# Tokens of a row by patch column instead of by image, with the scan's result turned back on ScalarE

### What does this kernel compute?

```python
h = tok(x)          # per patch: projection 768 -> 64 + four shifted 16s, then layernorm (g, b)
# gated scan along the 196 patches of an image
g = clip(sigmoid(z @ Wg.T), 0.05, 0.95);  z = layernorm(h)
s = (1 - g * (1 - A)) * s_before + g * (z @ B.T + bias_h)
h = h + (s @ C.T + z @ D.T + bias_y) / sqrt(128)
h = h + ffn0(layernorm(h))
# recurrence along the 196 patches of an image, 256 states
r = relu(layernorm(h) @ W_ih.T + b_ih + b_hh + r_before @ W_hh.T)
h = h + r @ W_out.T + b_out
# eight experts, the one with the largest logit: relu(z @ W1[e] + b1[e]) @ W2[e] + b2[e]
h = h + experts(layernorm(h))
```

### What was edited?

Within a row the tokens are now laid out by patch column, with the 64 images inside. The padded rows yp get one column of 64 on each side, hr holds its two halves of the states one after the other, and the host lays out input and output to match. The scan still runs in image order: VectorE writes inp and ScalarE writes decay through a rearranged view, and ScalarE copies the scan's result back into column order (turn) before the y projection.

```diff
@@ order of the pieces
-    ["h3n", "scan", "project0a", "h4"],
+    ["scan", "project0a", "turn", "h3n", "h4"],
@@ buffers
-PADDED = B * (SIDE + 1)
+PADDED = ROW + 2 * B
+        hsj = sb("hsj", [P, ROW])
-        hr = [sb(f"hr{i}", [P, SIDE, 2, B]) for i in range(2)]
+        hr = [sb(f"hr{i}", [P, 2, SIDE, B]) for i in range(2)]
+        def by_column(half):
+            return half.rearrange("p (j b) -> p j b", b=B)
+        def by_image(row, c):
+            return row[:].rearrange("p (b j) -> p j b", j=SIDE)[
+                :, c * SIDE // 2:(c + 1) * SIDE // 2, :]
@@ shifted rows (SyncE)
-                        sp.dma_start(dst[64:80, 0:PADDED - 1], mine[80:96, 2:]).then_inc(s_in, 16)
-                        sp.dma_start(dst[80:96, :], mine[64:80, 0:PADDED]).then_inc(s_in, 16)
+                        sp.dma_start(dst[64:80, :], mine[80:96, 2 * B:]).then_inc(s_in, 16)
+                        sp.dma_start(dst[80:96, :], mine[64:80, 0:ROW]).then_inc(s_in, 16)
@@ y projection (TensorE)
-                    if c == 0:
-                        pe.wait_ge(scan_done, u.count(1, 1))
+                    pe.wait_ge(turned, u.count(2, c + 1))
                     pe.matmul(dst[:, 0:HALF], wattn[:, 2, :],
-                              hs[u.par][:, c * HALF:(c + 1) * HALF],
+                              hsj[:, c * HALF:(c + 1) * HALF],
@@ output projection (TensorE)
-                        states = hr[w.par][:, :, k, c * B // 2:(c + 1) * B // 2]\
-                            .rearrange("p j b -> p b j")
+                        states = hr[w.par][:, k, c * SIDE // 2:(c + 1) * SIDE // 2, :]
@@ input projection (TensorE)
-                inputs = z3f[:].rearrange("p (b j) -> p j b", j=SIDE)[:, steps[0]:steps[-1] + 1:2, :]
+                inputs = z3f[:].rearrange("p (j b) -> p j b", b=B)[:, steps[0]:steps[-1] + 1:2, :]
@@ ScalarE
-                    dst = yp[v_.par][64:128, 1:].rearrange("p (b j) -> p b j", j=SIDE + 1)[
-                        :, c * B // 2:(c + 1) * B // 2, 0:SIDE]
-                    nc.scalar.activation(dst, src[64:128, 0:HALF].rearrange(
-                        "p (b j) -> p b j", j=SIDE), ACT.Identity).then_inc(left[name], 1)
+                    nc.scalar.activation(yp[v_.par][64:128, B + c * HALF:B + (c + 1) * HALF],
+                                         src[64:128, 0:HALF], ACT.Identity)\
+                        .then_inc(left[name], 1)
-                    nc.scalar.activation(decay[:, cols], gate[:, cols], ACT.Identity, bias=1.0,
+                    nc.scalar.activation(by_image(decay, c), by_column(gate[:, cols]),
+                                         ACT.Identity, bias=1.0,
                                          scale=a_minus_1[:, 0:1]).then_inc(decayed, 1)
+                if name == "turn" and u.valid():
+                    for c in range(2):
+                        if c == 0:
+                            act.wait_ge(scan_done, u.count(1, 1))
+                            if not u.first():
+                                act.wait_ge(did["y"], u.count(2, 0))
+                        nc.scalar.activation(by_column(hsj[:, c * HALF:(c + 1) * HALF]),
+                                             by_image(hs[u.par], c),
+                                             ACT.Identity).then_inc(turned, 1)
                     nc.scalar.activation(
-                        hr[s.par][:, steps[0]:steps[-1] + 1:2, :, :],
+                        hr[s.par][:, :, steps[0]:steps[-1] + 1:2, :].rearrange(
+                            "p m j b -> p j m b"),
@@ VectorE
                     dve.scalar_tensor_tensor(
-                        tok[d.par][64:128, :].rearrange("p (b j) -> p b j", j=SIDE),
-                        own[:, :, 0:SIDE], vec[64:128, 0:1], other[:, :, 0:SIDE],
-                        ALU.add, ALU.add).then_inc(tok_done, 1)
+                        tok[d.par][64:128, :], yp[d.par][64:128, B:B + ROW], vec[64:128, 0:1],
+                        sh[d.par][64:128, :], ALU.add, ALU.add).then_inc(tok_done, 1)
-                    dve.scalar_tensor_tensor(inp[:, cols], turn_bank("inputs", c)[:, 0:HALF],
-                                             wv(V_BH), gate[:, cols], ALU.add, ALU.mult)\
-                        .then_inc(left["inputs"], 1)
+                    dve.scalar_tensor_tensor(by_image(inp, c),
+                                             by_column(turn_bank("inputs", c)[:, 0:HALF]),
+                                             wv(V_BH), by_column(gate[:, cols]),
+                                             ALU.add, ALU.mult).then_inc(left["inputs"], 1)
                     if not u.early():
-                        dve.wait_ge(did["y"], u.count(2, -2))
+                        dve.wait_ge(turned, u.count(2, -2))
                     dve.tensor_tensor_scan(hs[u.par][:], decay[:], inp[:], 0.0, ALU.mult, ALU.add)\
```

More of the change, by code:

```diff
@@ L212, in build @@
         minus_half = sb("minus_half", [P, TILES])
-        zeros = sb("zeros", [P, PADDED])
+        zeros = sb("zeros", [P, ROW])
         xs = [sb(f"xs{i}", [P, KC, ROW]) for i in range(2)]
-        yp = [sb(f"yp{i}", [P, 1 + PADDED]) for i in range(2)]
-        sh = [sb(f"sh{i}", [P, PADDED]) for i in range(2)]
+        yp = [sb(f"yp{i}", [P, PADDED]) for i in range(2)]
+        sh = [sb(f"sh{i}", [P, ROW]) for i in range(2)]
         tok = [sb(f"tok{i}", [P, ROW]) for i in range(2)]
@@ L298, in build @@
         kept = sem("kept")
-        clipped, decayed = sem("clipped"), sem("decayed")
+        clipped, decayed, turned = sem("clipped"), sem("decayed"), sem("turned")
         split_done = sem("split_done")
@@ L395, in piece @@
                         s_in = shifts_in[f.par]
-                        sp.dma_start(dst[64:80, 0:PADDED - 1], mine[80:96, 2:]).then_inc(s_in, 16)
-                        sp.dma_start(dst[80:96, :], mine[64:80, 0:PADDED]).then_inc(s_in, 16)
+                        sp.dma_start(dst[64:80, :], mine[80:96, 2 * B:]).then_inc(s_in, 16)
+                        sp.dma_start(dst[80:96, :], mine[64:80, 0:ROW]).then_inc(s_in, 16)
                         if f.first():
                             sp.wait_ge(left["project1"], nxt.count(1, 1))
-                        below = yp[nxt.par][112:128, 1:] if nxt.valid() else zeros[0:16, :]
+                        below = yp[nxt.par][112:128, B:B + ROW] if nxt.valid() else zeros[0:16, :]
                         sp.dma_start(dst[96:112, :], below).then_inc(s_in, 16)
@@ L408, in piece @@
                                 sp.wait_ge(tok_done, f.count(1, 0))
-                            sp.dma_start(sh[nxt.par][112:128, :], mine[96:112, 1:])\
+                            sp.dma_start(sh[nxt.par][112:128, :], mine[96:112, B:B + ROW])\
                                 .then_inc(shifts_in[nxt.par], 16)
@@ L994, in piece @@
                         dve.wait_ge(did["d"], d.count(2, -2))
-                    own = yp[d.par][64:128, 1:].rearrange("p (b j) -> p b j", j=SIDE + 1)
-                    other = sh[d.par][64:128, :].rearrange("p (b j) -> p b j", j=SIDE + 1)
                     dve.scalar_tensor_tensor(
-                        tok[d.par][64:128, :].rearrange("p (b j) -> p b j", j=SIDE),
-                        own[:, :, 0:SIDE], vec[64:128, 0:1], other[:, :, 0:SIDE],
-                        ALU.add, ALU.add).then_inc(tok_done, 1)
+                        tok[d.par][64:128, :], yp[d.par][64:128, B:B + ROW], vec[64:128, 0:1],
+                        sh[d.par][64:128, :], ALU.add, ALU.add).then_inc(tok_done, 1)
                 if name == "tok_stats" and d.valid():
@@ L1214, in patch_rows @@
 def patch_rows(x):
-    t = np.asarray(x).reshape(B, 3, SIDE, PATCH, SIDE, PATCH).transpose(2, 1, 3, 5, 0, 4)
+    t = np.asarray(x).reshape(B, 3, SIDE, PATCH, SIDE, PATCH).transpose(2, 1, 3, 5, 4, 0)
     return np.ascontiguousarray(t.reshape(SIDE, KC, P, ROW).transpose(0, 2, 1, 3))
@@ L1276 @@
     got = np.asarray(r.results[0]["out"])
-    got = got.reshape(SIDE, B, SIDE, P).transpose(1, 0, 2, 3)
+    got = got.reshape(SIDE, SIDE, B, P).transpose(2, 0, 1, 3)
     return np.ascontiguousarray(got.reshape(B, SIDE * SIDE, P))
```

### Where does the old version spend its time?

One profiled execution on the slowest core, in us unless ns is written; L12 is line 12 of the kernel. 1 busy time (PEld: TensorE's weight loads), 2 busy tenths in 40 slices (PEclk: granted clock), 3 DMA queues, 4 the chain that ended last, 5 costly groups with the idle time before them and its releaser, 6 DMA issues.

```text
span 971.6 us, 21581 instructions
## 1 busy us (share of the span) xinstructions
PE 821.3 (85%) x7340; PEld 533.7 (55%) x7340; DVE 565.7 (58%) x2388; ACT 449.2 (46%) x996; POOL 413.0 (43%) x494
## 2 busy tenths in 40 slices
PE   5668999999999799989999999797978728999950
PEld 2334555656565556555555556565654417887640
DVE  5144748585868376765758685858575533454320
ACT  1254546464545346453636463636442214555430
POOL 0042413435353424442435353535222433787784
PEclk9878999999999799998999999998999858999985
DMA  8733030505050504131040102010101149998820
GB/s 287 239 124 125 2 124 2 164 2 164 2 164 1 166 1 129 36 110 56 12 153 6 45 5 55 1 40 2 40 2 40 39 149 291 289 295 257 254 72 11
DMA packets 51239, 96.09 MB, mean 99 GB/s; under 512 B 7626, under 2 KB 29779, under 8 KB 51138
## 3 DMA queue, kind: packets, MB, share of 16 engines
q1 hardware_dynamic: 42274, 74.22, 24.4%
q0 software_dynamic: 8288, 19.49, 5.6%
q10 hardware_dynamic: 576, 1.07, 0.3%
HBM read 69.70 MB, written 22.52 MB: 95 GB/s over the span
## 4 chain that ended last, share of the span: by engine, by line
PE 56%; DVE 19%; issue 10%; POOL 10%; DMA 2%; ACT 2%; POOLq 0%; DVEq 0%; SPq 0%; ACTq 0%
PE rbank L597 11%; PE pbank L486 9%; PE bank L531 9%; PE rbank L580 8%; POOL out L894 7%; PE bank L474 6%; PE bank L507 4%; DVE stats_h L973 3%; DVE hs L1039 3%; PE bank L544 2%; DVE hparts L1128 2%; DVE hparts L1125 2%; PE rbank L583 2%; DVE zh L1064 2%; PE pbank L615 1%
## 5 line engine op out<-in xcount | busy, mean ns | idle before, releaser
L597 PEld LDWEIGHTS rbank<-hparts,whhp 128*128 128x128 bf16 x4680 | 168.5, 101 | 115.6 <-issue 63.0
L597 PE MATMUL rbank<-hparts,whhp 128*128 128x64 bf16 x4680 | 185.8, 197 | 46.1 <-DVE hparts L1125 30.6
L1125 DVE TENSOR_SCALAR hparts<-rbank 128x128 bf16<-128x128 f32 x196 | 56.5, 288 | 177.4 <-PE rbank L597 163.8
L486 PE MATMUL pbank<-xs,wtok 128*128 128x448 f32 x336 | 141.1, 563 | 9.8 <-DMA xs<-in_x 9.8
L877 POOL DMA_INDIRECT places<-zh,placeu x98 | 98.5, 1005 | 33.5 <-issue 33.5
L580 PE MATMUL rbank<-z3f,wih 128*128 128x256 f32 (+1 forms) x224 | 97.5, 569 | 1.2 <-ACT z3f L662 1.2
L486 PEld LDWEIGHTS pbank<-xs,wtok 128*128 128x128 f32 x336 | 62.2, 196 | 60.0 <-issue 60.0
L894 POOL DMA_INDIRECT out<-h,fid x84 | 82.2, 978 | 22.9 <-issue 19.9
L531 PE MATMUL bank<-hr,wout 128*128 128x448 f32 x112 | 90.7, 944 | 0.8 <-ACT hr L725 0.8
L831 POOL TENSOR_TENSOR scale_h<-veps_h,minus_half 128x7 f32<-128x7 f32 x28 | 41.7, 1489 | 106.5 <-DVE veps_h L985 106.5
L674 ACT ACTIVATE z<-h,shift_h,scale_h 128x128 f32<-128x128 f32 x196 | 78.4, 482 | 17.4 <-POOL shift_h L831 17.4
(11 more groups left out here) (144 smaller groups left out, 1433.3 us busy)
## 6 DMA issues: line engine op xcount, KB each, us to landing
xs<-in_x SPq DMA_DIRECT2D x28, 1344.0 KB, 10.5
xs<-places SPq DMA_DIRECT2D x56, 260.0 KB
xs<-in_experts SPq DMA_DIRECT2D x56, 258.0 KB
sh<-yp SPq DMA_DIRECT2D x40, 60.0 KB, 2.3
places<-zh,placeu POOLq DMA_INDIRECT x98, 3.1
out<-h,fid POOLq DMA_INDIRECT x84
places<-pad ACTq DMA_DIRECT2D x4, 260.0 KB, 3.8
places<-pad SPq DMA_DIRECT2D x4, 260.0 KB, 4.1
```

Of the source, the lines that this page charges most:

```text
L486: ins = pe.matmul(pbank[c][:, 0:HALF], wtok[:, k, :], xs[v_.par][:, k, c * HALF:(c + 1) * HALF], start=(k == 0), stop=(k == KC - 1))
L597: ins = pe.matmul(rbank[j % 2][:, base + m * B:base + (m + 1) * B], whhp[other][:, k, m, :], hparts[(j + 1) % 2][:, part, k, :], start=Fal ...
L1125: dve.tensor_scalar(parts[:, 0, :, :], sums, 0.0, None, ALU.max)\
```

### How fast was the old version?

| what | value |
|---|---|
| time, median of 3 | 973.91 us |
| span of the profiled execution | 971.6 us |
| TensorE matmul busy | 821.3 us (85%) |
| TensorE weight load busy | 533.7 us (55%) |
| VectorE busy | 565.7 us (58%) |
| ScalarE busy | 449.2 us (46%) |
| GpSimd busy | 413.0 us (43%) |

### Did it help?

The edit saved 5.9% of the run time.

The changed kernel takes 914.39 us (median of 4 runs, 912.57 to 918.58) against 973.51 us before: a ratio of 0.9407, 95% interval 0.9384 to 0.943, so 59.1 us less. The prediction was 912 us.

A forecast was written before the change was run, and what follows sets the result against it. The second layer's recurrence sets the pace, with TensorE the chain where pieces are long. 4.9 us gained less 0.5 us for the turn gives 4.4 us per row, 14 rows, 62 us: 974 - 62 = 912 us, range 895 to 936.

The forecast's parts named there:

- The gain is the contiguous reads: Output and input projections on TensorE: contiguous moving operands were to take about 6.0 us of work off each row.
- the sum: Whole kernel: 4.9 us gained less 0.5 us lost, net 4.4 us per row over 14 rows, 62 us.
- TensorE's 6.0 us per row: Both projections: TensorE loses about 6.0 us of work per row, of which 4.9 us was to end the row sooner.
- 3.1 of work: Output projection: two sets of four matmuls per row, each 3.08 us strided against 1.51 contiguous, about 3.1 us saved.
- counted at 2.3: Input projection, per row: 1.9 us from the 256-column sets, plus 0.4 counted of 1.0 us from the 192-column sets.
- VectorE takes over: From the scan on: VectorE is busy nearly without a break, its work shows between faster pieces; 5.4 us cut to 4.9.
- The price of the turn: Ahead of the y projection: two ScalarE activations of about 0.66 us each, counted as 0.5 us lost per row.
- its rival: ScalarE and VectorE slowed by stride like TensorE: turn, decay, inp twice as long, about 976 us; chance of slower 0.03.
- That the rest of the row swallows it: After the scan: the 1.01 us TensorE waits for VectorE soon after swallows most of the first turn activation.
- the 4.4 forecast: Every row: net gain of 4.4 us, counted for 14 rows alike.
- 62 us forecast: Whole kernel: 14 rows at 4.4 us net, taking 974 us to 912 us.

### Why was the prediction right, and which of its terms were off?

**The gain is the contiguous reads: right, and shown.** The main cause of the 59.1 us is that TensorE no longer reads the output and the input projection's moving operand with a stride. With only the output projection's read strided again the kernel took 954.2 us, with both strided 984.7 us: the two reads are worth 39.8 + 30.6 = 70.3 us, and everything else in the change costs about 10.5 us against the kernel before. A 448-column fp32 matmul lasts 589 ns contiguous and 944 ns with a stride; on the chain four took 1.59 and 3.08 us. The Trainium skill, "SBUF — State Buffer", in its note on cachelines in the section "Door 1: The DMA port swizzle", says that an access which crosses to a new 16-byte line pays, so that four fp32 elements are as far as one strides for free. The strides here, 14 elements (56 bytes) and more, lie beyond it, and at the full granted clock the trace agrees; no run here tried a short stride.

**At the lower clock the contiguous read gains nothing, and the sum did not have that.** The same set of four 256-column matmuls of the input projection, strided before and contiguous after, near the start of the run, where the granted clock was 0.50 (1.2 GHz) in both:

```profile
86.63 2.10 PE rbank L580 x4
```

```profile
93.04 2.07 PE rbank L561 x4
```

At the full clock the set took 1.83 and 0.97 us. So here the measurement limits the page's rule: at 0.50 the stride cost 0.03 us. The set that follows TensorE's long pause, at 442.5 us before and 420.5 after, again at 0.50, took 1.74 us strided and 1.71 contiguous. A set at the same place of a row at the full clock took 1.75 and 0.86. So the strided set lasts about as long at either clock (1.75 and 1.74 us), and it is the contiguous one that profits from the full clock. Most of the run is at the full clock, so few sets are concerned.

**How much of TensorE's 6.0 us per row shows: right within a few per cent.** The prediction counted 6.0 us per row less of TensorE's work and let 4.9 of them show, because VectorE paces the row from the scan on. The runs give 70.3 / 14 = 5.0, and the rows of the middle say the same, with 50.3 us each with both reads strided and 45.3 in the changed kernel. By parts, the output projection gave 2.8 (3.1 of work) and the input projection 2.2 (counted at 2.3).

**VectorE takes over: right.** Its share of the chain went from 19% to 28%, and the chain is VectorE's until 16 us after the start of the scan, where it was back on TensorE after 9 to 10 us before.

**The price of the turn: mis-sized, and for the wrong reason.** The sum allowed 0.5 us per row for turning the scan's result. The step that failed is "two activations on ScalarE that turn the scan's result, at about 0.66 us each", taken from the row of an activation that writes contiguously. With a stride they took 968 ns each, decay rose from 660 to 1070 ns and inp on VectorE from 684 to 1002 ns, which the sum did not count. The prediction had the stride on these engines only as its rival, at twice the time; it is 1.5 to 1.6 times. With both reads strided again, what is left of the change costs 10.5 us, or 0.75 us per row if it is spread over 14 rows, against the 0.5 in the sum.

**That the rest of the row swallows it: right, but only in the middle of the run.** With both reads strided again a row in the middle of the run, from the second scan to the last, took 50.3 us against 50.1 before, so the turn and the strided writes cost 0.2 us there. TensorE waited 14.5 us for the turned result where it had waited 2.9 for the scan's, and 11.3 us less for VectorE's splits. Most of the cost stood outside these rows, 6.1 us before the second scan and 3.1 us after the last.

In the changed kernel the second scan starts 7.1 us later. The first scan is 2.4 us late (69.6 against 67.2), of which 1.7 us are there before any scan work: the first row's tokens were added up that much later, after a transfer of the shifted copies of 7.2 instead of 5.4 us (5.4 to 7.0 us in the other kernels with the changed transfers). The next 4.0 us are lost right behind the first scan, in the y projection (pairs of 448-column matmuls, L517 and L513, then L499 and L496) and the token projection after it, before and then after:

```profile
69.28 1.02 PE bank L517 x2
70.30 0.75 PE bank L513 x2
71.06 0.75 PE bank L517 x2
71.81 1.50 PE pbank L486 x4
...
74.93 1.45 DVE stats_h L973 x7
```

```profile
72.70 1.86 PE bank L499 x2
74.56 1.49 PE bank L496 x2
76.05 1.49 PE bank L499 x2
77.55 2.17 PE pbank L469 x4
...
81.34 1.45 DVE stats_h L965 x7
```

The turn itself makes the y projection start about 1.0 us later. Its pairs and the four matmuls behind them then take 7.0 us instead of 4.0, though all are contiguous in both kernels, because the granted clock is 1.00 throughout in the kernel before, and in the changed one 0.50 (1.2 GHz) until 78.0 us, within the token projection. TensorE had waited 2.5 us for the turned result just before, and 1.3 us for the scan's in the kernel before. The last 0.7 us come before the second scan, where inp is written twice at 0.98 instead of 0.68 us. With both reads strided again the same pairs took 1.86, 1.49 and 1.49 us after a wait of 2.5 us. Behind that kernel's last scan the pairs are slow again (1.49, 1.49 and 1.23 us), and 2.2 of the 3.1 us are lost there; in the changed kernel TensorE waited 2.5 us there too and the clock stayed full. With the image order taken away the pairs behind the first scan took 1.02, 0.75 and 0.75 us after a wait of 1.1 us.

So most of the cost is the turn's wait behind the first and the last scan and the lower clock that was seen behind it in some of these places; the sum spread its terms evenly over 14 rows and had no clock in it. In the changed kernel the 12 rows from the second scan to the last gain 4.8 us each, more than the 4.4 forecast, the end gains 4.5 us and the start loses 7.1. That 62 us forecast and 59 measured lie so close is partly luck.

Taking the image order away altogether, at the price of scanning over the wrong neighbours, gave only 6.7 us (907.7 us): TensorE's wait for the scan's result fell by 15.9 us and its wait for the splits rose by 15.8.

What stays open is how much of the 10.5 us is the turn's alone. No run held the clock, and the kernel without the turn, which still writes decay and inp with a stride, had the low clock behind its first scan too (1.49 us for the contiguous pair, after a wait of 1.4 us).

### What carries over to other kernels?

Compare the time per column of every matmul with that of its neighbours of the same type: one that takes 1.6 to 2 times as long may read its moving operand with a stride. Look at the granted clock of its stretch first, since at 0.50 a contiguous read takes about as long as a strided one. Where TensorE sets the pace at the full clock, choosing the layout so that TensorE reads contiguously was worth nearly all of the difference here. A stride that has to stay somewhere is better placed on an engine with slack, but look ahead to who paces next: here the gain stopped being TensorE's once VectorE's work from the scan on was the chain, and from then on relieving the wait for the scan only lengthened the next wait. Cost the moved stride by a row that has it, and look at the fill and the drain separately from the steady rows: a wait that other rows' pieces hide in the middle stands open there, and the clock may fall behind it.

### What did the runs show of the hardware?

- The moving operand's stride costs by the read and not by the tile: hr with 128 elements between neighbours (before) or 64 (its read put back) 944 ns, hs with 14 elements 956 ns, for 448 fp32 columns, against 565 ns (hs, contiguous, before) and 589 ns (hr, contiguous, after).
- It costs TensorE this only at the full granted clock: four 256-column matmuls took 1.83 us strided and 0.97 contiguous at 1.00, and 2.10 and 2.07 us at 0.50.
- ScalarE and VectorE pay less: writing 448 fp32 elements with a stride of 14 took 1070 against 660 ns on ScalarE and 1002 against 684 ns on VectorE, about 0.9 and 0.7 ns more per element. Reading with it on ScalarE (the turn, 968 ns) cost 0.7 ns more per element, if a contiguous copy takes the 660 ns of decay; none was run.
- Two long pieces named issue stand in the chain, two rows apart, as the turns of the program's loop are: 5.2 and 4.9 us before, and with both reads strided again, but 6.2 and 6.1 us after, and 6.2 and 5.9 with only the output projection's read put back. In all four kernels TensorE goes on 7.1 to 7.5 us after the start of the 256-column input set that stands ahead of the pause (432.43 to 439.52 us before, 410.14 to 417.53 after). So the pause grew by about what the set ahead of it got shorter, and that set gains next to nothing; what the pause waits for no run shows.
